# Two graph layers on eight cores: new lists for loads, degrees and own products, and new constants for the planner of slots

## The chip, the cores and the metric

The kernel runs on the 8 cores of one Trainium2 chip, each core with the same program and its own data; no core talks to another. The time is the device time of the slowest core in microseconds. Matrix work runs on TensorE (PE in the rows; PEld is its weight load), elementwise work on VectorE (DVE) and ScalarE (ACT), loads are issued by SyncE (SP), and a few constants come from GpSimd (POOL).

## The reference, cut to what matters

```python
def gnn0(h, adj, weight, bias):            # layer 0, n = 4096 tokens of 128 features
    a = adj + eye(n)
    d = rsqrt(sum(a, axis=1))
    return (d[:, None] * a * d[None, :]) @ (h @ weight) + bias

def gnn1(h, adj, W, B):                    # layer 1
    msg = h @ W + B
    sens = exp(-(1 / adj - 1) ** 2 / (2 * 0.5 * 0.5))
    return where(adj < 1, sens, 0) @ msg

h = maximum(layernorm(x), 0); x = x + gnn0(h, adj, weight0, bias0)
h = maximum(layernorm(x), 0); x = x + gnn1(h, adj, W1, B1)
```

All is float32. `adj` is 4096 x 4096 (64 MB) and not symmetric in its values.

## The kernel before, in words

Each core gives 512 of the 4096 rows of the result ("own" rows, the last ones in the core's numbering), but layer 1 needs layer 0's result of all tokens, so every core computes layer 0 whole and reads all of `adj`.

**Cells.** The 3584 rows that are not own are cut in 14 groups of 256 (`STEPS`), the columns in 16 groups of 256 (`PAIRS`). A cell is one group of rows by one group of columns: 256 KB, 262,144 bytes, two tiles of 128 columns by 256 rows, turned so that TensorE can contract over the columns. A product for a pair of row groups `j` (0 to 6) and a column group `g` multiplies the scaled features `support` of `g` with the cells (2j, g) and (2j+1, g) into a bank of PSUM: two tiles, each as two instructions of 512 columns where the slots of the two cells are less than 32 apart in the right order (line 554), else as four of 256 (line 559).

**Steps.** `support` of a column group g can be scaled only when its tokens' degrees are known, that is, when row group g has been loaded and added up on VectorE. So the work goes in steps. In step s TensorE makes seven products with column group s, and at place `DEGREE_AT[s]` among them the degree sums of row group s+1 (`degree_sums`, line 536), from which ScalarE makes the scale of the next step (`scale_support`). The loads for step s are row group s+1 (16 - s cells, its columns s to 15) and column group s (rows s+2 to 13, 12 - s cells), in groups of up to four cells. `HEADS[s] = (at, count)` orders them: `at` groups of the row, then `count` cells of the column, then the rest of the row, then the rest of the column. Row group 0 (16 cells) comes first of all, so 16, 44, 70, 94, 116, 136, 154, 170 cells have been asked for at the ends of row 0 and of steps 0 to 6.

**Sums.** VectorE adds each row load into `row_part` (lines 856 to 873), folds it (884, 889), and adds the sum over the columns that came earlier (894), which `add_column` collects (909, 912). A slot may be loaded anew when both its product and its sum are through.

**Loaded twice.** A cell with a row below `AGAIN[g]` is added up and dropped, and loaded again before its product; for the last two column groups that is so for all rows.

**Own rows.** The own rows' part of `adj` comes in 8 pieces of 1 MB, four tiles each. Piece p is loaded behind the last load of row group `OWN_LOAD[p]` into the slots 4p to 4p+3; SyncE waits until the products and sums of whatever lies there are through (`wait_slots`, lines 408 and 409), and these slots may hold cells that are used up to the degree sums of `OWN_LOAD[p]`. TensorE multiplies the pieces at the start of step `OWN_PRODUCT[p]` (line 573); VectorE adds them up for the own degrees (line 941), collects the product (998, early or late in the stage by `ACC_EARLY`), and masks them for layer 1 (919). ScalarE and VectorE then make layer 1's weights in stages (729 to 738, 925), with as many tiles a stage as `EDGE_TILES` gives.

**The tail.** After step 13 come degree sums 14 (line 530), the last own pieces, the products of column groups 14 and 15 slab by slab, and the stages of layer 1 (lines 597 to 654).

**The planner.** `place()` runs on the host and gives each cell a slot out of 95. It walks through the loads with a model clock for the memory, TensorE and VectorE (`CELL_TIME`, `PRODUCT_TIME`, `SUM_TIME`, `DEGREE_TIME`, `SCALE_TIME` and three starts), and takes for each load the slots with the least modelled wait, then those whose next duty begins soonest after the cell's last use. `APART` is its price for two cells of a pair that lie wrongly, `SPREAD` for slots with a stride over one, and a load is cut in smaller ones where that waits less (`AT_ONCE`). SyncE issues the loads in this order and waits for each load's slots.

Of the kernel before, what the change touches and what calls it, by code (L numbers as in the profile page):

```python
# [34 lines left out]
STEPS = (N - OWN) // W  # L35
# [31 lines left out]

AGAIN = {10: 1, 12: 1, 13: 2, STEPS: STEPS, STEPS + 1: STEPS}  # L70
OWN_LOAD = [7, 8, 9, 10, 11, 12, 13, 13]
EDGE_TILES = {8: 4, 9: 2, 10: 6, 11: 4, 12: 2, 13: 2, 14: 2, 16: 4, 17: 2, 19: 4}
EDGES_FROM = min(EDGE_TILES)
DEGREE_AT = [2, 5, 4, 4, 5, 5, 6, 6, 6, 3, 4, 3, 2, 5]
OWN_AT = 0
OWN_LATE = 0
HEADS = [(3, 4), (2, 0), (3, 1), (4, 4), (1, 3), (4, 1), (4, 0), (2, 0), (2, 0), (3, 2), (2, 0), (2, 1), (2, 2), (4, 0)]
CONSTS_AT = 9
ROW0_FROM = 3
PROJECT_LAG, LAYER1_LAG, RESIDUAL_LEAD = 2, 3, 1  # L80
ORDER = [0, 1, 2, 3, 4, OTHER, 5, 6]
PLACE = [ORDER.index(j) for j in range(SLABS)]
LAYER1_ORDER = [j for j in range(OTHER) if j != ORDER[-1]] + [OTHER, ORDER[-1]]
ACC_EARLY = (5, 6, 7, 8, 9, 10, 11, 12,)
OWN_PRODUCT = [max(s + OWN_LATE, min(2 * p + 2, STEPS)) for p, s in enumerate(OWN_LOAD)]

CELL_TIME, PRODUCT_TIME, SUM_TIME, DEGREE_TIME, SCALE_TIME = 0.893, 1.751, 0.783, 4.273, 1.211
DMA_START, PE_START, TOKENS_END = 9.27, 30.797, 26.76
APART = 12.109
SPREAD, AT_ONCE = 0.473, 0.014  # L90


class Load:
# [9 lines left out]
def order_of_loads():  # L103

    def groups(kind, line, first, end):
        cells = [(line, n) if kind == "row" else (n, line) for n in range(first, end)]
        return [Load(kind, cells[a:a + GROUP]) for a in range(0, len(cells), GROUP)]

    loads = groups("row", 0, 0, PAIRS)
    for s in range(STEPS):  # L110
        if s + 1 < STEPS:
            row, (at, count) = groups("row", s + 1, s, PAIRS), HEADS[s]
            head = min(s + 2 + count, STEPS)
            loads += row[:at] + groups("column", s, s + 2, head) + row[at:] + groups("column", s, head, STEPS)
        if s + 2 in AGAIN and s + 2 < STEPS:
            loads += groups("again", s + 2, 0, AGAIN[s + 2])
    for r in range(0, max(AGAIN.values()), GROUP):
        for g in range(STEPS, PAIRS):
            loads += groups("again", g, r, min(r + GROUP, AGAIN[g]))
    return loads  # L120


def order_of_products():
# [3 lines left out]
    for s in range(STEPS):  # L127
        for j in range(OTHER):
            if j == DEGREE_AT[s]:
                work.append(("degree", s + 1))  # L130
# [14 lines left out]
def dropped(cell):  # L145

    return cell[0] < AGAIN.get(cell[1], 0)


def place():  # L150
# [16 lines left out]

    own_from = [degree_at[s] for s in OWN_LOAD]
    own_after = [row_end[s] for s in OWN_LOAD]

# [30 lines left out]
    def free_until(slot):  # L201

        if slot < OWN_SLOTS:
            return own_from[slot // per_piece]
        if slot >= BASE:
            return degree_at[STEPS]
        if EDGE0 <= slot < XB0:
            return degree_at[EDGES_FROM]
        return degree_at[STEPS - 1] if XB0 <= slot < XB0 + XB else len(used_up)

    def fits(cell, slot, n, held):

        if slot >= BASE and n <= row_end[last_group(slot)]:
            return False
        if not held:
            if slot < OWN_SLOTS:
                return n <= own_after[slot // per_piece]
            if EDGE0 <= slot < XB0:
                return n <= row_end[EDGES_FROM]
            return not XB0 <= slot < XB0 + XB or n <= row_end[STEPS - 1]  # L220
        if used_up[cell] >= free_until(slot):
            return False

        if MSG0 <= slot < EDGE0:
            return cell[1] < STEPS or PLACE[cell[0] // 2] <= PLACE[slot - MSG0] + PROJECT_LAG
        return cell[1] < STEPS or slot >= XB0 + XB

    def apart(cell, slot):

        other = slot_of.get((cell[0] ^ 1, cell[1]))  # L230
        return other is not None and not 0 < (slot - other) * (1 if cell[0] % 2 else -1) < 32
# [9 lines left out]
    def rated(cell, kind, n):  # L241
# [3 lines left out]
        return [None if use[x] >= len(product_end) or not fits(cell, x, n, held) else  # L245
                free_until(x) - end + (APART if held and apart(cell, x) else 0) for x in range(SLOTS)]

# [49 lines left out]
def graph_layers():  # L297
# [22 lines left out]
    with ExitStack() as ctx:  # L320
# [85 lines left out]
        def wait_slots(eng, slots):  # L406

            eng.wait_ge(summed, sums_through(max(last_load[x] for x in slots)))
            eng.wait_ge(multiplied, max(free_after[x] for x in slots))
# [21 lines left out]
        own_steps = sorted(set(OWN_PRODUCT))  # L431
        own_behind = {s: max([rows[s][-1]] + columns[s - 1][-1:], key=number.get) for s in set(OWN_LOAD)}

        def edges_of(time, lag):


            begun = sum(n for t, n in EDGE_TILES.items() if t < time - lag)
            return range(begun // EDGE_T, (begun + EDGE_TILES.get(time - lag, 0)) // EDGE_T)

# [4 lines left out]
        def _(sp):  # L444
            for j in range(SLABS):
                sp.dma_start(xt[j], xt_d[j]).then_inc(xt_in[j], 16)  # L446
            for turn, load in enumerate(loads):
# [21 lines left out]
                for p in range(PIECES):  # L469
                    if load is own_behind[OWN_LOAD[p]]:  # L470
                        wait_slots(sp, range(p * OWN_SLOTS // PIECES, (p + 1) * OWN_SLOTS // PIECES))
# [351 lines left out]
        def _(dve):  # L823
            def refine(done, base, seed, square_of, tmp, out):

                dve.tensor_tensor(tmp, seed, seed, ALU.mult).then_inc(done, 1)
                dve.wait_ge(done, base + 1)
                dve.tensor_tensor(tmp, tmp, square_of, ALU.mult).then_inc(done, 1)
                dve.wait_ge(done, base + 2)
                dve.tensor_scalar(tmp, tmp, -0.5, 1.5, ALU.mult, ALU.add).then_inc(done, 1)  # L830
                dve.wait_ge(done, base + 3)
                dve.tensor_tensor(out, seed, tmp, ALU.mult).then_inc(done, 1)
# [100 lines left out]
            def add_own(p):  # L933

                dve.wait_ge(own_in[p], 16)
                for k in range(p * PIECE_K, (p + 1) * PIECE_K):
                    if k == 1:
                        dve.tensor_tensor(own_sum[:, :], own[:, 0, :], own[:, 1, :], ALU.add).then_inc(own_summed, 1)
                    elif k > 1:
                        dve.wait_ge(own_summed, k - 1)  # L940
                        dve.tensor_tensor(own_sum[:, :], own_sum[:, :], own[:, k, :], ALU.add).then_inc(own_summed, 1)  # L941
# [49 lines left out]
            def add_own_products(s):  # L991
                n = own_steps.index(s)
                dve.wait_ge(own_multiplied, n + 1)
                if n == 0:
                    dve.tensor_copy(own_acc[:, :], bank[OTHER][:, :]).then_inc(own_out, 1)
                    return
                dve.wait_ge(own_out, n)
                dve.tensor_tensor(own_acc[:, :], own_acc[:, :], bank[OTHER][:, :], ALU.add).then_inc(own_out, 1)
# [10 lines left out]
            for n in range(TRIOS):  # L1009
# [3 lines left out]
                                .rearrange("p (t f) -> p t f", f=D + 1)).then_inc(support_raw, 1)  # L1013
                if ROW0_FROM <= n < ROW0_FROM + len(rows[0]):
                    sum_row(rows[0][n - ROW0_FROM], 0)
            for load in rows[0][max(TRIOS - ROW0_FROM, 0):]:
                sum_row(load, 0)
# [3 lines left out]
            for s in range(STEPS + 1):  # L1021
                for load in (x for x in summable if s and (x in columns[s - 1] or s < STEPS and x in rows[s])):
# [4 lines left out]
                    if load is rows[1][0]:  # L1027
                        dve.wait_ge(seed0_ready, 1)
                        refine(newton0, 0, vseed[:, :], var[:, :], vtmp[:, :], rstd0[:, :])
                    if load is rows[s][-1] and s - 1 in own_steps and s - 1 in ACC_EARLY:  # L1030
                        add_own_products(s - 1)
                for p in range(PIECES):
                    if OWN_LOAD[p] == s - 1:
                        add_own(p)
                if s - 1 in own_steps and s - 1 not in ACC_EARLY:
                    add_own_products(s - 1)
# [66 lines left out]
```

## Time and profile before

| what | value |
|---|---|
| median of 3 runs | 352.87 us (352.56 to 356.23) |
| profiled execution, its own time | 354.01 us |
| its span, slowest core (0) | 352.5 us |
| spans of the 8 cores | 346.2 to 352.5 us |
| TensorE busy | 316.1 us (90%) |
| VectorE busy | 250.3 us (71%) |
| ScalarE busy | 147.8 us (42%) |
| moved | 80.52 MB, 228 GB/s over the span |

The span runs from the first to the last instruction of a core; the profiled execution's own time holds 1.5 us more that lie around it. TensorE's instructions overlap, so a busy TensorE may still run at half its clock; the granted clock tells that.

### The profile page before, as it was taken

How to read it: one execution, taken by the hardware profiler on the slowest of the kernel's cores; microseconds unless marked ns; L12 is line 12 of the kernel's file. 1: busy time of each engine (PE TensorE's matmuls, PEld its weight loads, DVE VectorE, ACT ScalarE, POOL GpSimd, SP SyncE). 2: the span in 40 equal slices, each digit the busy share in tenths (PEclk: the TensorE clock that was granted, in tenths of full speed). 3: DMA queues.
4: the chain of work that ended last, by engine and by line, in shares of the span. 5: the costliest groups of instructions: out<-in, count | busy, mean ns of one | idle time of the engine just before them, and what ended most of it. 6: DMA issues, size and time to landing. Idle time of an engine off the chain costs nothing.

```text
span 352.5 us, 4766 instructions; the slowest of 8 cores (346.2 to 352.5 us)
## 1 busy us (share of the span) xinstructions
PE 316.1 (90%) x1140; PEld 191.4 (54%) x1140; DVE 250.3 (71%) x432; ACT 147.8 (42%) x352; POOL 2.8 (1%) x20
## 2 busy tenths in 40 slices
PE   4994583996869899889999899999999999999997
PEld 2874341464425654546464566566774666556664
DVE  0189956979597959657989899989633886884541
ACT  3332230031203023030307925999739648849500
POOL 3000000000000000000000000000000000000000
PEclk9999699699969999999999999999999999999999
DMA  8999999999998899798997739173999410100000
GB/s 175 321 331 350 338 334 347 333 337 338 317 341 290 271 319 315 258 304 285 326 323 250 235 123 306 54 269 95 289 315 350 149 58 30 33 0 0 2 0 31
DMA packets 20666, 80.52 MB, mean 228 GB/s; under 512 B 2208, under 2 KB 2976, under 8 KB 15008
## 3 DMA queue, kind: packets, MB, share of 16 engines
q1 hardware_dynamic: 19632, 79.18, 68.2%
q10 hardware_dynamic: 1008, 1.05, 1.0%
q8 instruction: 10, 0.16, 0.2%
q14 instruction: 16, 0.13, 0.2%
HBM read 79.95 MB, written 0.26 MB: 228 GB/s over the span
## 4 chain that ended last, share of the span: by engine, by line
PE 41%; DMA 29%; DVE 17%; issue 7%; ACT 3%; SPq 2%; DVEq 1%; ACTq 0%
DMA store<-adj_cells 29%; PE bank L554 15%; PE bank L559 11%; PE bank L634 5%; PE bank L573 5%; DVE row_part L863 4%; DVE store L919 2%; DVE store L909 2%; DVE row_part L873 2%; PE bank L624 1%; SPq L468 1%; DVE row_part L884 1%; PE bank L645 1%; ACT store L732 1%; SPq L446 1%
## 5 line engine op out<-in xcount | busy, mean ns | idle before, releaser
L554 PE MATMUL bank<-store,support 128*128 128x512 f32 x300 | 142.6, 616 | 13.0 <-DMA store<-adj_cells 12.9
L554 PEld LDWEIGHTS bank<-store,support 128*128 128x128 f32 x300 | 57.5, 197 | 75.3 <-issue 74.3
L559 PE MATMUL bank<-store,support 128*128 128x256 f32 x296 | 70.6, 387 | 8.8 <-DMA store<-adj_cells 4.5
L559 PEld LDWEIGHTS bank<-store,support 128*128 128x128 f32 x296 | 56.7, 194 | 26.6 <-issue 20.0
L863 DVE TENSOR_TENSOR row_part<-row_part,store 128x1024 f32<-128x1024 f32 x40 | 49.0, 1225 | 19.6 <-DMA store<-adj_cells 16.6
L695 ACT ACTIVATE degree<-bank 128x2 f32<-128x2 f32 (+1 forms) x15 | 2.5, 169 | 138.5 <-PE bank L536 133.2
L573 PE MATMUL bank<-store,support 128*128 128x512 f32 x64 | 28.7, 593 | 1.0 <-DMA store<-adj_own 1.0
L634 PE MATMUL bank<-store 128*128 128x512 f32 x56 | 25.1, 594 | 0.0
L925 DVE TENSOR_TENSOR store<-store 128x1024 f32<-128x1024 f32 x16 | 19.2, 1222 | 8.2 <-ACT store L734 8.1
L941 DVE TENSOR_TENSOR own_sum<-own_sum,store 128x512 f32<-128x512 f32 x30 | 20.7, 691 | 5.2 <-DMA store<-adj_own 2.8
L912 DVE TENSOR_TENSOR store<-store 128x256 f32<-128x256 f32 (+3 forms) x28 | 22.0, 787 | 2.9
L909 DVE TENSOR_TENSOR store<-store 128x256 f32<-128x256 f32 (+3 forms) x28 | 21.9, 781 | 0.8 <-DMA store<-adj_cells 0.8
L573 PEld LDWEIGHTS bank<-store,support 128*128 128x128 f32 x64 | 12.1, 190 | 15.4 <-issue 15.2
L919 DVE SCALAR_TENSOR_TENSOR store<-store 128x1024 f32<-128x1024 f32 x16 | 19.0, 1219 | 0.0
L732 ACT ACTIVATE store<-store,tiny 128x1024 f32<-128x1024 f32 x16 | 18.2, 1137 | 0.0
L729 ACT ACTIVATE store<-store 128x1024 f32<-128x1024 f32 x16 | 16.8, 1049 | 2.8 <-issue 1.8
L734 ACT ACTIVATE store<-store 128x1024 f32<-128x1024 f32 x16 | 16.9, 1058 | 1.5
L730 ACT ACTIVATE store<-store 128x1024 f32<-128x1024 f32 x16 | 16.7, 1045 | 0.0
L738 ACT ACTIVATE store<-store 128x1024 f32<-128x1024 f32 x16 | 16.1, 1042 | 0.0
L634 PEld LDWEIGHTS bank<-store 128*128 128x128 f32 x56 | 10.2, 190 | 10.7 <-issue 10.7
L873 DVE TENSOR_TENSOR row_part<-row_part,store 128x512 f32<-128x512 f32 x20 | 13.8, 692 | 2.0
L491 PE MATMUL bank<-store,centre 128*128 128x512 f32 x16 | 10.8, 777 | 4.4 <-POOL from_rest_centred L818 4.4
(98 smaller groups left out, 295.2 us busy)
## 6 DMA issues: line engine op xcount, KB each, us to landing
store<-adj_cells SPq DMA_DIRECT2D x38, 1024.0 KB, 14.5
store<-adj_cells SPq DMA_DIRECT2D x46, 256.0 KB, 9.8
store<-adj_own SPq DMA_DIRECT2D x8, 1024.0 KB, 7.1
store<-adj_cells SPq DMA_DIRECT2D x10, 768.0 KB, 11.7
store<-adj_cells SPq DMA_DIRECT2D x14, 512.0 KB, 10.6
store<-x_turned SPq DMA_DIRECT2D x8, 256.0 KB, 6.5
store<-x_tiles SPq DMA_DIRECT2D x5, 256.0 KB, 2.5
store<-x_tiles ACTq DMA_DIRECT2D x3, 256.0 KB, 11.4
```

Of the source, the lines that this page charges most:

```text
L554: last = pe.matmul(bank[j][:, :].rearrange("p (h w) -> p h w", w=W), support[:, k, 0:D], cut, start=first, stop=False, skip_group_check=True)
L559: last = pe.matmul(bank[j][:, half], support[:, k, 0:D], store[:, slot, a, :], start=first and n == 0, stop=False, skip_group_check=True)
L573: last = pe.matmul(bank[OTHER][:, :], support[:, k, 1:D + 1], own[:, k, :], start=k == pieces[0] * PIECE_K, stop=k == (pieces[-1] + 1) * P ...
L634: pe.matmul(bank[0][:, :], message[:, k, :], own[:, k, :], start=n == 0 and t == 0, stop=False, skip_group_check=True)
L732: act.activation(t, t, ACT.Ln, bias=tiny[:, :]).then_inc(edge_log, 1)
L863: add = dve.tensor_tensor(pair, pair, c[:, at:at + 2], ALU.add)
L873: add = dve.tensor_tensor(half[0], half[0], c[:, at], ALU.add)
L909: dve.tensor_tensor(out, out, c[:, :, 0, :], ALU.add).then_inc(col_added, 1)
L912: dve.tensor_tensor(out, out, c[:, :, 1, :], ALU.add).then_inc(summed, 1)
L919: dve.scalar_tensor_tensor(edge_tiles(q), edge_tiles(q), 1.0, edge_tiles(q), ALU.is_lt, ALU.mult).then_inc(masked, 1)
L925: dve.tensor_tensor(edge_tiles(q), edge_tiles(q), recip[q % RECIPS], ALU.mult).then_inc(divided, 1)
L941: dve.tensor_tensor(own_sum[:, :], own_sum[:, :], own[:, k, :], ALU.add).then_inc(own_summed, 1)
```

## The change

The lists and constants at the head of the file get new values; no function changes.

```diff
-AGAIN = {10: 1, 12: 1, 13: 2, STEPS: STEPS, STEPS + 1: STEPS}
-OWN_LOAD = [7, 8, 9, 10, 11, 12, 13, 13]
-EDGE_TILES = {8: 4, 9: 2, 10: 6, 11: 4, 12: 2, 13: 2, 14: 2, 16: 4, 17: 2, 19: 4}
+AGAIN = {11: 1, 12: 2, STEPS: STEPS, STEPS + 1: STEPS}
+OWN_LOAD = [7, 8, 9, 11, 12, 12, 13, 13]
+EDGE_TILES = {8: 4, 9: 2, 10: 2, 11: 4, 12: 4, 13: 2, 14: 2, 15: 2, 16: 2, 17: 2, 18: 2, 19: 4}
-DEGREE_AT = [2, 5, 4, 4, 5, 5, 6, 6, 6, 3, 4, 3, 2, 5]
+DEGREE_AT = [2, 4, 3, 4, 4, 4, 5, 5, 6, 4, 6, 6, 4, 4]
-HEADS = [(3, 4), (2, 0), (3, 1), (4, 4), (1, 3), (4, 1), (4, 0), (2, 0), (2, 0), (3, 2), (2, 0), (2, 1), (2, 2), (4, 0)]
+HEADS = [(3, 4), (4, 4), (2, 4), (3, 4), (1, 3), (3, 0), (3, 4), (3, 0), (2, 0), (2, 2), (2, 2), (3, 2), (3, 2), (4, 0)]
-ROW0_FROM = 3
+ROW0_FROM = 1
-ACC_EARLY = (5, 6, 7, 8, 9, 10, 11, 12,)
+ACC_EARLY = (5, 6, 7, 8, 9, 10, 11,)
-CELL_TIME, PRODUCT_TIME, SUM_TIME, DEGREE_TIME, SCALE_TIME = 0.893, 1.751, 0.783, 4.273, 1.211
-DMA_START, PE_START, TOKENS_END = 9.27, 30.797, 26.76
-APART = 12.109
-SPREAD, AT_ONCE = 0.473, 0.014
+CELL_TIME, PRODUCT_TIME, SUM_TIME, DEGREE_TIME, SCALE_TIME = 0.808, 1.441, 0.598, 1.446, 3.401
+DMA_START, PE_START, TOKENS_END = 3.474, 43.475, 5.593
+APART = 15.298
+SPREAD, AT_ONCE = 0.09, 0.003
```

With the new `OWN_LOAD`, `OWN_PRODUCT` goes from 7, 8, 9, 10, 11, 12, 14, 14 to 7, 8, 9, 11, 12, 12, 14, 14.

## Rows read from the trace of the kernel before

**Rows 1.** The page, part 2, slowest core: busy tenths in 40 slices of 8.8 us.

```profile
PE   4994583996869899889999899999999999999997
```

**Rows 2.** Spans and mean granted clock of the cores.

```profile
core 0: 352.5 us, clock 0.971
...
core 2: 346.2 us, clock 0.961
```

**Rows 3.** Stretches of core 0: busy time (instructions) by engine, clock, DMA share, GB/s.

```profile
core 0: us, PE busy (x) PEld busy (x) DVE busy (x) ACT busy (x) POOL busy (x), PEclk, DMA share, GB/s
...
70.00:80.00 10.00, 9.66 (x35) 5.83 (x33) 7.65 (x9) 2.95 (x14) 0.00 (x0) 1.00 1.00 338
...
110.00:120.00 10.00, 9.12 (x34) 6.01 (x33) 7.72 (x8) 0.20 (x1) 0.00 (x0) 1.00 0.80 261
...
140.00:150.00 10.00, 8.88 (x29) 5.34 (x29) 6.84 (x9) 0.06 (x1) 0.00 (x0) 1.00 0.76 254
...
320.00:330.00 10.00, 10.00 (x47) 6.17 (x45) 4.34 (x12) 7.50 (x11) 0.00 (x0) 1.00 0.00 0
```

**Rows 4.** TensorE in order of time: start, duration, instructions, idle before and its releaser.

```profile
62.34 6.49 PE L554 MATMUL bank<-store,support 128*128 128x512 f32 x8 [6.21 <-DMA store<-adj_cells]
...
82.69 1.96 PE L559 MATMUL bank<-store,support 128*128 128x256 f32 x8 [3.03 <-DMA store<-adj_cells]
...
100.39 6.24 PE L554 MATMUL bank<-store,support 128*128 128x512 f32 x8 [4.96 <-DMA store<-adj_cells]
...
120.02 1.97 PE L559 MATMUL bank<-store,support 128*128 128x256 f32 x8 [0.90 <-DMA store<-adj_cells]
...
131.95 1.97 PE L559 MATMUL bank<-store,support 128*128 128x256 f32 x8 [0.56 <-DMA store<-adj_cells]
134.53 1.96 PE L554 MATMUL bank<-store,support 128*128 128x512 f32 x4 [0.61 <-DMA store<-adj_cells]
...
148.45 3.67 PE L554 MATMUL bank<-store,support 128*128 128x512 f32 x8 [1.12 <-DMA store<-adj_cells]
151.96 0.50 PE L536 MATMUL bank<-ones,row_sum 128*128 128x1 f32 x4
...
155.30 3.67 PE L573 MATMUL bank<-store,support 128*128 128x512 f32 x8 [1.02 <-DMA store<-adj_own]
...
197.01 0.58 PE L536 MATMUL bank<-ones,row_sum 128*128 128x1 f32 x4 [1.06 <-DVE own_acc L998]
...
207.86 1.89 PE L559 MATMUL bank<-store,support 128*128 128x256 f32 x8
209.59 5.31 PE L554 MATMUL bank<-store,support 128*128 128x512 f32 x12
214.74 0.50 PE L536 MATMUL bank<-ones,row_sum 128*128 128x1 f32 x4
```

**Rows 5.** TensorE's waits from 115 us on, cores 2 and 6: total, times, longest.

```profile
core 2 of [0, 1, 2, 3, 4, 5, 6, 7], span 346.2 us
engine line waited for: us in total, times, longest us
PE bank L554 <- DMA store<-adj_cells: 0.9, 1, 0.9
...
core 6 of [0, 1, 2, 3, 4, 5, 6, 7], span 351.4 us
engine line waited for: us in total, times, longest us
PE bank L559 <- DMA store<-adj_cells: 2.7, 1, 2.7
PE bank L554 <- DMA store<-adj_cells: 1.1, 1, 1.1
PE bank L536 <- DVE own_acc L998: 0.9, 1, 0.9
```

**Rows 6.** VectorE in order of time: row 3's sum, and the last own sums.

```profile
83.12 0.43 DVE L894 TENSOR_TENSOR row_sum<-row_sum,store 128x256 f32<-128x256 f32 x1 [0.17 <-DVE row_sum L889]
...
252.98 3.08 DVE L941 TENSOR_TENSOR own_sum<-own_sum,store 128x512 f32<-128x512 f32 x4 [0.52 <-DMA store<-adj_own]
```

**Rows 7.** SyncE's issues of own pieces: one in time order, and their time to landing.

```profile
241.69 0.82 SPq L472 DMA_DIRECT2D store<-adj_own  x2
...
DMA to landing us min/median/max: 6.6/7.1/12.8
```

**Rows 8.** The page, part 5: one of ScalarE's five instructions for a group of edges.

```profile
L732 ACT ACTIVATE store<-store,tiny 128x1024 f32<-128x1024 f32 x16 | 18.2, 1137 | 0.0
```

## The prediction

> **What bounds the kernel now.** I read the busy tenths first, then the spans of the cores, then stretches of ten microseconds, then TensorE's instructions in order of time with what ended each gap. The profiled execution took 354.01 us, 352.5 of it span; the median of the runs is 352.87. I make the sum against the span and take the same difference off the median.
>
> TensorE is busy through the last 150 us [rows 1], where the memory is nearly idle [rows 3]. So the end stands at "the last moment when TensorE had to wait, plus all products left", and the change can gain only waits. The price of a product comes from three rows: eight 256-column instructions start at 207.86 and the next begins at 209.59; twelve of 512 columns run from there to 214.74 [rows 4]. Four instructions of 512 columns take 1.72 us, eight of 256 take 1.73. A product of two cells (I call it an item) is thus 1.72 us whether the planner put its cells a stride apart or not. That settles a large part of the diff: the price APART cannot move TensorE's time in either direction beyond 0.01 us an item.
>
> The gaps are of two kinds. Up to about 110 us the memory runs at 338 GB/s [rows 3], and TensorE waits for cells: 6.21 us before 62.34, 3.03 before 82.69, 4.96 before 100.39 [rows 4]. A cell is 262,144 bytes, so 0.78 us at that rate. After the first and the third of these gaps the eight instructions behind them took 6.49 and 6.24 us instead of 3.44, half speed; after the second they ran at full speed [rows 4]. From 110 us the rate sags, 261 GB/s in 110 to 120 and 254 in 140 to 150 [rows 3]: loads that wait for a slot. In that region the slowest core has six more gaps: 0.90, 0.56, 0.61 and 1.12 us for cells, 1.02 for the first own piece, 1.06 before the degree sums at 197.01 [rows 4], 5.27 us in all. Core 2, with the same program, has 0.9 us there, and its span is 346.2 instead of 352.5 [rows 2, 5]; core 6, at 351.4, has 3.8 us of waits for cells there and 0.9 for the vector engine [rows 5]. So these gaps explain most of what separates the slowest core from the quickest.
>
> **The lists, part by part.** From the two loop functions the order of cells follows by counting. HEADS differs in ten places, but most give the same list, since a count of rows at or above the groups that a row has means "whole row first". The order changes in steps 2, 3 and 5 alone.
>
> Step 2: cells (4..7, 2) come after 8 cells of row 3 instead of 14 and one more. The product that waited 3.03 us before 82.69 needs cell (5, 2), which was the 19th cell of its step and is now in the 12th: 7 x 0.78 = 5.5 us sooner, so that gap goes. But DEGREE_AT[2] goes from 4 to 3, and row 3 now ends with the 18th cell instead of the 15th. Its sum was ready at 83.12 + 0.43 = 83.55 [rows 6]; three cells more and the two additions for the column ahead of it make about 86. TensorE would be there at 79.7 + 1.72 = 81.4, and waits some 4.6 us: the gap changes its cause and grows. The degree then stands near 86.2, where it stood, with one item more behind it.
>
> Step 3: cell (5, 3) is in the 16th cell instead of the 17th, 0.8 us sooner. TensorE, one item behind from step 2, waits about 2.7 us instead of 4.96. A gap of 3.03 us left full speed behind it and gaps of 4.96 and 6.21 did not [rows 4], so the half-speed stretch probably moves from 100 us to the wait before degree 3, where slack of 2.7 us takes up most of it. That is up to 3 us gained at the end of step 3, and it isn't kept: the product at 120.02 waits for cell (9, 4), the 135th, whatever was gained, and row 5's sum ends about 0.6 us after that. With DEGREE_AT[4] from 5 to 4, TensorE waits for the sum instead: 0 to 0.6 us more, swallowed like the rest by the waits at 131.95 and later.
>
> The Trainium skill, "TensorE: Matmul & The Clock Gate", part 1, says that the array's clock is gated by half once the array has been idle and comes back after sustained work. It speaks against a longer wait before degree 3. The half-speed rows above agree; by the rule the wait costs 1.7 to 3 us more where it stands, and the sum is the same, since both ends are ahead of the wait for cell (9, 4).
>
> Step 5: the head of one cell is gone. Cell (7, 5) was the 12th of its step, and comes now with the group that ends at the 15th, 2.3 us later; cell (9, 5), the 16th, comes 0.8 us sooner. The product that waited 0.56 at 131.95 waits longer, the one at 134.53 not at all: +0.9 us at that place if the memory keeps its pace, and this is before the wait at 148.45, which swallows it.
>
> Degrees: a degree later in its step gives the row's sum more time and the scaling less. The scaling takes ScalarE 2.95 us, all its work between 70 and 80 us [rows 3]. The least cover in the new list is one item and an own product (DEGREE_AT of 6 in steps 8, 10, 11, each followed by own products): 1.72 + 3.43 = 5.15 us. Enough, so zero; without that cover it would be 2.95 - 1.72 = 1.2 us each. DEGREE_AT[9] from 3 to 4 gives the sum awaited at 197.01 one item more, 1.72 against 1.06: **-1.06 us**. DEGREE_AT[6] from 6 to 5 puts two items between degree 7 (151.96) and the own product that waited 1.02 us at 155.30; its load can be released by an item earlier: **-1.02 us**, if the slots come free as early.
>
> Own loads: pieces 3 and 4 move a step back, and their products to steps 11 and 12, where they stand one item behind a degree at place 6. A piece's slots may be held until that degree. The last three with this layout, in steps 7 to 9, cost 1.02, 0 and 0 us, a mean of 0.34. For two of them **+0.7 us**. The upper bound: landing takes at least 6.6 us [rows 7]. Issued one item ahead of the degree, TensorE arrives 1.72 + 0.36 + 1.72 = 3.8 us later, a stall of 2.8 us; issued only at the degree, 4.5. The lower bound is zero, since a product can't start before TensorE gets there. What queues behind the waiting load on SyncE is row 12 or 13; row 12 has an own product and six items (13.7 us) before its degree, so nobody feels it. For row 13 it is 2 pieces of products and four items, also 13.7 us, against 3 MB of loads (9.3 us at 338 GB/s) and some 4 us of sums: just enough.
>
> The Trainium skill, "DMA: Bandwidth & Descriptors", section "Anatomy of one DMA", fits a load (from another issuing path) with 2.0 us plus bytes over 436 GB/s: an estimate of 4.4 us for a piece of 1 MB, and a stall of 0.6 instead of 2.8. The measured 6.6 decides.
>
> Degree 14: from degree 13 there were ten items, now seven, 12.0 us. Pieces 6 and 7 were issued at 241.69, and their sums ended at 252.98 + 3.08 = 256.06 [rows 6, 7], 14.4 us later. Issued 1.7 us before degree 13, as now, they end within 0.3 us of need: 0 to 2 us, I take 0 beside the mean above.
>
> The rest: one cell fewer is loaded twice (32 to 31), 0.78 us of a memory with room. ROW0_FROM 1 lets row 0 be added as it lands, but the copies then come after it on VectorE; TensorE's first degree moves by under 0.5 us, ahead of waits for cells. One group of edges more falls into the last seven stages: on ScalarE five instructions of about 1.1 us [rows 8], in stretches where it has 2.5 us of 10 free [rows 3]: 0 to 1 us, taken as 0.
>
> Slots: all constants of the planner change, so nearly every cell may get another slot. What it does to the four waits for cells (0.90 + 0.56 + 0.61 + 1.12 = 3.2 us) the trace can't show. It can be 3.2 gained, or as much lost. I take half, **-1.6 us**: core 2, where the memory was quicker, loses nearly nothing with the old slots.
>
> Sum: -1.06 - 1.02 + 0.7 - 1.6 = -3.0 us; 349.5 span, **349.9 us** as a median.
>
> **Rivals.** (a) All waits after 110 us go, as on core 2, and the 2 us that the memory lost in 110 to 120 (10 us x (338 - 261)/338 = 2.3) come back: 352.87 - 5.3 - 2 = 345.6; with the waits alone 347.6. For it: core 2. Against it: cell (9, 4) is bound by bytes, not slots. (b) The waits only change places, because arrival and not the plan sets them; the steps 2, 3 and 5 are swallowed: 352. For it: each gain I worked out before 120 us is lost at the next wait for cells. (c) Slower: pieces 3 and 4 are held by cells used just before their degree. The planner prefers a slot whose next duty begins soonest after the cell's last use, so this is natural. It decides once a piece's load is issued less than 6.6 us before TensorE reaches its product; two stalls of 2.8 us to 4.5 us, less the 2.1 us of sure gains: 356.4 to 359.8.
>
> **How the numbers follow.** This kernel's measurement tells about 1% from no change, 3.5 us. Chances: my forecast 0.40 (348.3 to 351.5), (a) 0.25, (b) 0.20, (c) 0.15. Faster by over 1% needs less than 349.34: all of (a) and two fifths of the forecast, 0.41. Slower by over 1% needs more than 356.4: most of (c), 0.13. Within 1%: 0.46. The range leaves a tenth out on either side: 345.6 to 356.4.
>
> **What would show it.** Right: the gap before 82.69 is gone and one of about 4.6 us stands before degree 3, ended by VectorE; the gap near 100 is shorter and full speed follows; no gap at degree 10 and hardly one at the first own product. Wrong: gaps of over 1.5 us before the own products of steps 11 and 12 or before degree 14, or gaps for cells between 120 and 150 us that sum to more than 3.2 us on the slowest core. Should TensorE wait anywhere after 200 us for more than 1 us, the claim that the tail is fixed fails.

## The result, and the profile after

The changed kernel takes 352.73 us (median of 20 runs, 351.54 to 357.62); the kernel before, run beside it, 354.39 (352.56 to 356.23). The ratio is 0.9966, 95% interval 0.9950 to 0.9981: 0.34% faster, about 1.2 us. Forecast were 3.0 us, 0.84%. So the sign was right, the time is in the range, and the size is less than half of what I said. The run of 357.62 us fell in a slower state that some executions of any kernel show; the ratio and the means below leave such runs out.

Spans of the profiled execution by core:

```profile
core: us from the first to the last instruction, mean granted TensorE clock
core 0: 349.3 us, clock 0.961
...
core 6: 345.3 us, clock 0.965
core 7: 350.0 us, clock 0.941
```

The slowest core fell from 352.5 to 350.0 [rows 2], but its mean clock fell too, to 0.941; and the mean of the eight spans fell by less, from 349.5 to 348.1. The page's busy tenths of core 7, TensorE and its granted clock:

```profile
PE   5993678892999699999999999999999999999997
...
PEclk9996669897699879999999999999999999999999
```

Against [rows 1], TensorE has no slice under 9 from the fifteenth on: the dents between 120 and 200 us (slices 17, 18 and 20) are gone. In exchange the tenth slice (79 to 87 us) falls from 6 to 2 and the fourteenth (114 to 122 us) from 8 to 6, and in slices 14 and 15 the clock sags.

TensorE in order of time, core 7 (the columns are those of [rows 4]):

```profile
62.96 6.83 PE L554 MATMUL bank<-store,support 128*128 128x512 f32 x12 [2.93 <-DMA store<-adj_cells]
...
78.68 1.88 PE L554 MATMUL bank<-store,support 128*128 128x512 f32 x4
86.91 0.98 PE L536 MATMUL bank<-ones,row_sum 128*128 128x1 f32 x4 [6.35 <-DVE row_sum L894]
87.75 9.80 PE L554 MATMUL bank<-store,support 128*128 128x512 f32 x16
...
105.47 0.58 PE L536 MATMUL bank<-ones,row_sum 128*128 128x1 f32 x4 [1.04 <-DVE row_sum L894]
...
116.31 1.88 PE L554 MATMUL bank<-store,support 128*128 128x512 f32 x4
120.83 0.98 PE L536 MATMUL bank<-ones,row_sum 128*128 128x1 f32 x4 [2.64 <-DVE row_sum L894]
121.67 3.76 PE L559 MATMUL bank<-store,support 128*128 128x256 f32 x8
125.22 2.92 PE L554 MATMUL bank<-store,support 128*128 128x512 f32 x4
...
154.66 3.60 PE L573 MATMUL bank<-store,support 128*128 128x512 f32 x8
...
196.82 0.50 PE L536 MATMUL bank<-ones,row_sum 128*128 128x1 f32 x4
...
245.31 0.58 PE L536 MATMUL bank<-ones,row_sum 128*128 128x1 f32 x4 [0.54 <-DVE own_acc L998]
```

What to see: the gap before 82.69 of [rows 4] is gone, and one of 6.35 us stands before degree 3 (86.91), ended by VectorE's row sum. The gap near 100 is now 1.04 us before degree 4, also for a row sum. Degree 5 waits 2.64 us for row 5's sum, and the product behind it takes 3.76 us instead of 1.9: half speed, as [rows 4] shows it at 62 and 100 us. That this is the clock is told by the granted clock of core 7 between 120 and 130 us, the third number from the end of this row, 0.66:

```profile
120.00:130.00 10.00, 9.17 (x25) 6.62 (x26) 7.77 (x10) 3.04 (x14) 0.00 (x0) 0.66 1.00 329
```

From there to the end TensorE waits once for over 0.5 us; its first own piece (154.66) and degree 10 (196.82) wait for nothing. VectorE shows why degree 3 is late, with one column load added between the row's:

```profile
77.83 1.23 DVE L909 TENSOR_TENSOR store<-store 128x1024 f32<-128x1024 f32 x1 [0.85 <-DMA store<-adj_cells]
79.16 1.23 DVE L912 TENSOR_TENSOR store<-store 128x1024 f32<-128x1024 f32 x1
80.89 3.88 DVE L863 TENSOR_TENSOR row_part<-row_part,store 128x1024 f32<-128x1024 f32 x3 [0.50 <-DMA store<-adj_cells]
...
86.33 0.43 DVE L894 TENSOR_TENSOR row_sum<-row_sum,store 128x256 f32<-128x256 f32 x1 [0.17 <-DVE row_sum L889]
```

The sum ends at 86.76; before it ended at 83.55 [rows 6].

The slowest core is another one each time, so I made the account over all eight. One instant is common to all versions: the start of the first product of step 5 (no own piece comes before it, and the work behind it is the same in the versions below but for the moment of degree 5). From the instructions in order of time of each core, with means over the cores:

| kernel | first product of step 5 | from there to the end | TensorE's gaps over 0.45 us in that part | mean span |
|---|---|---|---|---|
| before | 125.5 | 224.0 | 2.5 | 349.5 |
| changed | 128.1 | 220.0 | 0.2 | 348.1 |

So the change loses 2.6 us up to this instant and gains 4.0 behind it. Of the 4.0, 2.3 are gaps over 0.45 us that vanished: 1.8 before the tail, and one of 0.47 in the tail of every core. The tail as a whole took 1.25 us less on all eight cores, so 0.8 beyond that gap; before, TensorE waited there twice:

```profile
302.21 1.02 PE L615 MATMUL bank<-share,store 128*128 128x1 f32 x8 [0.48 <-ACT store L758]
...
310.40 1.13 PE L624 MATMUL bank<-weight,store 128*128 128x128 f32 x8 [0.20 <-DVE var L979]
```

The same two places after the change, without a gap:

```profile
300.34 0.95 PE L615 MATMUL bank<-share,store 128*128 128x1 f32 x8
...
308.13 1.14 PE L624 MATMUL bank<-weight,store 128*128 128x128 f32 x8
```

From the first line-601 instruction (275.47 before, 274.23 after) to the start of the line-645 products (346.27, 343.75) are 70.80 us before and 69.52 after for the same instructions. The remaining 0.9 of the 4.0 us I can't place.

This account is of one execution of each kernel, and the changed kernel's has the lowest mean span of its twenty runs (348.1). Over all these runs it is 349.1 us, and 348.6 in the twelve runs of the repetition below, beside which the kernel before has 349.1. So the mean core gains 0 to 0.5 us. Most of the 1.2 us is a smaller spread: the slowest core lay 2.7 to 3.4 us above the mean core before and lies 2.2 to 2.3 us above it now.

### The profile page after: what moved, and what is told of

It is laid out like the page before. It is cut to its first block, busy times and chain, and to the rows that moved or that the text cites. A ratio compares the mean times of both kernels' runs of the same rounds, so it can differ in the third digit from the quotient of the medians.

```text
span 350.0 us, 4680 instructions; the slowest of 8 cores (345.3 to 350.0 us)
## 1 busy us (share of the span) xinstructions
PE 319.2 (91%) x1132; PEld 193.1 (55%) x1132; DVE 247.3 (71%) x419; ACT 147.9 (42%) x352; POOL 2.8 (1%) x20
## 4 chain that ended last, share of the span: by engine, by line
PE 61%; DMA 22%; DVE 9%; SPq 4%; issue 3%; DVEq 0%
PE bank L554 26%; DMA store<-adj_cells 22%; PE bank L559 12%; PE bank L634 7%; PE bank L573 6%; DVE row_part L863 5%; SPq L468 3%; PE bank L624 2%; PE bank L601 2%; PE bank L615 2%; DVE own_sum L941 1%; PE bank L536 1%; PE bank L645 1%; SPq L446 1%; DVE row_part L884 1%
## 5 line engine op out<-in xcount | busy, mean ns | idle before, releaser
L554 PE MATMUL bank<-store,support 128*128 128x512 f32 x308 | 148.1, 626 | 2.9 <-DMA store<-adj_cells 2.9
L554 PEld LDWEIGHTS bank<-store,support 128*128 128x128 f32 x308 | 61.2, 203 | 68.4 <-issue 67.2
L863 DVE TENSOR_TENSOR row_part<-row_part,store 128x1024 f32<-128x1024 f32 x46 | 56.3, 1225 | 24.6 <-DMA store<-adj_cells 21.3
L559 PE MATMUL bank<-store,support 128*128 128x256 f32 x280 | 68.7, 395 | 3.9 <-ACT support L718 3.9
L559 PEld LDWEIGHTS bank<-store,support 128*128 128x128 f32 x280 | 55.0, 198 | 20.7 <-issue 14.0
L573 PE MATMUL bank<-store,support 128*128 128x512 f32 x64 | 28.4, 592 | 0.0
L912 DVE TENSOR_TENSOR store<-store 128x1024 f32<-128x1024 f32 (+3 forms) x26 | 21.7, 835 | 2.7
L909 DVE TENSOR_TENSOR store<-store 128x1024 f32<-128x1024 f32 (+3 forms) x26 | 21.5, 828 | 1.3 <-DMA store<-adj_cells 1.3
L536 PE MATMUL bank<-ones,row_sum 128*128 128x1 f32 x56 | 9.1, 266 | 14.6 <-DVE row_sum L894 10.0
L536 PEld LDWEIGHTS bank<-ones,row_sum 128*128 128x128 f32 x56 | 9.6, 228 | 20.9 <-issue 20.7
L573 PEld LDWEIGHTS bank<-store,support 128*128 128x128 f32 x64 | 12.2, 190 | 14.5 <-issue 14.4
L856 DVE TENSOR_TENSOR row_part<-store 128x1024 f32<-128x1024 f32 x10 | 12.2, 1220 | 10.7 <-DMA store<-adj_cells 10.7
```

The source lines that it names most:

```text
L536: last = pe.matmul(bank[DEG_BANK][:, k:k + 1], row_sum[:, s % 2][:, tile_cols(t)], ones[:, 0:1], start=True, stop=True)
L554: last = pe.matmul(bank[j][:, :].rearrange("p (h w) -> p h w", w=W), support[:, k, 0:D], cut, start=first, stop=False, skip_group_check=True)
L559: last = pe.matmul(bank[j][:, half], support[:, k, 0:D], store[:, slot, a, :], start=first and n == 0, stop=False, skip_group_check=True)
L573: last = pe.matmul(bank[OTHER][:, :], support[:, k, 1:D + 1], own[:, k, :], start=k == pieces[0] * PIECE_K, stop=k == (pieces[-1] + 1) * P ...
L863: add = dve.tensor_tensor(pair, pair, c[:, at:at + 2], ALU.add)
L909: dve.tensor_tensor(out, out, c[:, :, 0, :], ALU.add).then_inc(col_added, 1)
```

## The experiments

Each ran in five rounds beside the kernel before; ratios are to that kernel, which had medians of 353.5 to 354.4 us. Where a kernel has one or two lines more, the line numbers in its rows are higher by that.

**Theory A**: the new plan takes the late waits away, and part of that gain is lost again at degree 5, by the wait and by the half clock behind it. **Rival B**: arrival of cells fixes that moment whatever the places. **Rival C**: the lists and not the slots took the late waits away.

**The places of degree 5 and degree 3.** Slots and loads are planned with the changed kernel's lists and stay as they are; only TensorE's order is altered afterwards.

```diff
     loads, work, slot_of, free_after, last_load = place()
+    work = order_of_products([2, 4, 3, 4, 5, 4, 5, 5, 6, 4, 6, 6, 4, 4])   # degree 5 later
+    # with degree 3 later: [2, 4, 4, ...]; both: [2, 4, 4, 4, 5, 4, ...]
```

> The changed kernel (ratio 0.9966 to the kernel before) with degree sums 5 back at place 5 of step 4, every slot and every load left as the changed kernel has them. Theory A: of the gain, 2 to 3 us are lost at degree 5, where TensorE waits 2.6 to 3.7 us for row 5's sum and then works 3.4 to 6.8 us at half clock; with one more product ahead of the degree the wait shrinks to 1 to 2 us and the half clock behind it goes on most cores: ratio 0.988 to 0.993. Rival B: arrival of cell (9, 4) sets this moment, so the wait changes its name and nothing else: ratio 0.995 to 0.998.

Measured: 351.85 us, 0.9928 (0.9901 to 0.9955).

> The changed kernel with degree sums 3 back at place 4 of step 2 and nothing else altered. Theory A: TensorE's wait before degree 3 falls from 5 to 7 us to 3 to 5 us; the product gained is given back in front of degree 5, which stays where row 5's sum ends (120.1 to 121.7 us on the eight cores before): ratio 0.995 to 0.999, as the changed kernel. Rival D: the long wait costs time to the end: ratio 0.990 to 0.994.

Measured: 351.84 us, 0.9941 (0.9911 to 0.9971).

> As e1, and degree sums 3 back at place 4 of step 2 as well. Theory A: the 5 to 7 us wait before degree 3 falls to 3.5 to 5 us, but what it frees is given back at the next wait for a sum or a cell before 121 us, so the ratio is that of e1 within 0.002. Rival D: the half clock behind the long wait before degree 3 costs time to the end: 0.004 better than e1.

Measured: 351.12 us, 0.9921 (0.9892 to 0.9950), the lowest of all, though not to be told from degree 5 later alone. Degree 5 later, the slowest core (1):

```profile
118.58 1.97 PE L560 MATMUL bank<-store,support 128*128 128x256 f32 x8 [1.72 <-DMA store<-adj_cells]
120.39 0.50 PE L537 MATMUL bank<-ones,row_sum 128*128 128x1 f32 x4
...
131.33 1.97 PE L560 MATMUL bank<-store,support 128*128 128x256 f32 x8 [1.38 <-DMA store<-adj_cells]
```

The wait for the sum is gone, a shorter one for cell (9, 4) is in its place, and full speed follows on seven of eight cores. The next wait is the one for cell (7, 5) that I had worked out for the new order of step 5. Degree 3 later shortened the wait before degree 3 to 2.6 to 4.1 us and left that before degree 5 (1.1 to 4.5 us); its ratio lies between the two bands, and its interval reaches into both. In its profiled execution nothing moved at degree 5 or behind it, as the account below shows, which speaks for theory A; the mean over all its runs, further below, doesn't quite.

**Spare products in the wait.** The wait stays, and TensorE works through it.

```diff
+    for _ in range({5: 12}.get(s, 0)):          # the second run: {3: 24, 5: 12}
+        pe.matmul(bank[DEG_BANK][:, 2 * P:3 * P], support[:, 0, 0:D], ident[:, :], start=True, stop=True)
     pe.wait_ge(row_folded, sum(folds(n) for n in range(s + 1)))
```

> The changed kernel with twelve spare products of 128 columns (ident as the moving side, 2.7 us by the rows of line 601) ahead of degree sums 5, into columns of the bank that nobody reads. They fill the wait of 2.6 to 3.7 us for row 5's sum and change nothing else. Theory A: the wait stays and its half clock goes, which is worth 1.7 us on most cores and 3.4 on two: ratio 0.990 to 0.994. Rival E: the wait itself is the loss and the half clock behind it is made up later: ratio 0.995 to 0.998. If the sum is ready before the spare products are through, they cost up to 1 us: 0.998 to 1.000.

Measured: 350.55 us, 0.9942 (0.9910 to 0.9974). Its slowest core (4):

```profile
117.36 2.84 PE L534 MATMUL bank<-ident,support 128*128 128x128 f32 x24
120.64 0.58 PE L538 MATMUL bank<-ones,row_sum 128*128 128x1 f32 x4 [0.44 <-DVE row_sum L896]
121.08 1.97 PE L561 MATMUL bank<-store,support 128*128 128x256 f32 x8
```

The product behind the degree takes 1.97 us instead of 3.76, and the granted clock is 1.00 from 115 to 130 us. From degree 5 to degree 6 are seven items on either kernel: 12.5 to 13.0 us on all eight cores here, 14.2 to 14.3 us on five cores of the changed kernel and 15.7 and 15.8 on two, 12.6 on the one where the clock stayed up.

> As the run with spare products ahead of degree sums 5 (ratio 0.9942), and 24 spare products (5.3 us) ahead of degree sums 3 too. They take the half clock away from 83 to 93 us, 3 to 5 us of TensorE's time. Theory A: that time goes into longer waits for the sums of rows 4 and 5, and the ratio stays within 0.002 of 0.9942. Rival D: it is kept, 0.985 to 0.990.

Measured: 351.59 us, 0.9944 (0.9914 to 0.9974): no more than the first, so what half speed costs before 100 us is swallowed in this kernel. On its slowest core (3):

```profile
81.70 5.52 PE L534 MATMUL bank<-ident,support 128*128 128x128 f32 x48
87.06 0.51 PE L538 MATMUL bank<-ones,row_sum 128*128 128x1 f32 x4
87.42 7.11 PE L556 MATMUL bank<-store,support 128*128 128x512 f32 x16
...
99.95 3.67 PE L556 MATMUL bank<-store,support 128*128 128x512 f32 x8 [1.97 <-DMA store<-adj_cells]
105.27 0.58 PE L538 MATMUL bank<-ones,row_sum 128*128 128x1 f32 x4 [1.65 <-DVE row_sum L896]
```

Sixteen instructions take 7.11 us instead of 9.80, and a wait for cells that the changed kernel's core 7 did not have follows.

> The changed kernel unaltered, beside the runs of this call: ratio 0.995 to 0.998 by every theory.

Measured: 352.36 us, 0.9977 (0.9953 to 1.0002), beside the first of the two.

The account of above for these versions, means over the eight cores of the profiled executions:

| kernel | first product of step 5 | from there to the end | gaps in that part | mean span |
|---|---|---|---|---|
| changed, again | 129.1 | 220.1 | 0.1 | 349.2 |
| degree 5 later | 124.7 | 222.9 | 2.0 | 347.6 |
| degree 3 later | 127.9 | 220.2 | 0.2 | 348.1 |
| both later | 124.6 | 222.4 | 1.9 | 346.9 |
| spare products at 5 | 126.1 | 220.9 | 0.6 | 346.9 |
| spare products at 3 and 5 | 126.3 | 221.2 | 0.7 | 347.5 |

Theory A's part on degree 5 holds in the traces: with degree 5 at its old place the instant comes 3.4 us sooner than in the changed kernel (4.4 sooner than in its repetition), and with the wait kept and the clock held up, 2.0 (3.0) sooner. But TensorE then runs into cells, own pieces and vector work again, 0.6 to 2.0 us of gaps, so a part is given back. Rival B falls: the moment moved. Degree 5 itself starts at 120.1 to 121.3 us, in the mean over the cores, in all the kernels here; what follows it differs.

The ratios' intervals overlap (0.9901 to 0.9955, 0.9910 to 0.9974, against 0.9950 to 0.9981), since a ratio goes by the slowest core. The mean span of the eight cores scatters less. Here it is over all runs, with the kernel before run beside each (standard error of a difference 0.1 to 0.2 us):

| kernel | runs | mean span | kernel before | difference |
|---|---|---|---|---|
| changed, again | 12 | 348.6 | 349.1 | -0.5 |
| degree 5 later | 6 | 347.3 | 349.3 | -2.0 |
| degree 3 later | 12 | 347.7 | 349.1 | -1.4 |
| both later | 6 | 347.2 | 349.3 | -2.1 |
| spare products at 5 | 12 | 347.0 | 349.1 | -2.1 |
| spare products at 3 and 5 | 11 | 347.5 | 349.1 | -1.6 |

So the half clock behind degree 5 has a price that reaches the end: with the wait kept and only the clock held up, the mean core ends 1.6 us sooner. Rival E falls. Degree 3 later alone gains 0.9 us on the changed kernel, which rival D expected and theory A didn't; on top of degree 5 later it gains nothing, and spare products before degree 3 gain nothing on top of those before degree 5. In its profiled execution two cores wait only 1.1 and 1.4 us before degree 5 and keep full speed behind it. Whether that is how the 0.9 us comes about is open.

**Constants and lists apart.**

```diff
-CELL_TIME, PRODUCT_TIME, SUM_TIME, DEGREE_TIME, SCALE_TIME = 0.808, 1.441, 0.598, 1.446, 3.401
+CELL_TIME, PRODUCT_TIME, SUM_TIME, DEGREE_TIME, SCALE_TIME = 0.893, 1.751, 0.783, 4.273, 1.211
 ...                              # and the other seven numbers; the second run is the reverse
```

> The changed kernel's lists with the planner's nine constants, APART, SPREAD and AT_ONCE of the kernel before: only the slots and the cuts of loads are undone. Theory A: the new slots took away the waits for cells after 120 us (5.3 us on the slowest core before); with the old constants some of them come back and the slowest core shows 2 to 5 us of gaps between 120 and 200 us: ratio 1.000 to 1.010. Rival C: the lists (later degrees, later own pieces) took them away, the slots are of no account: ratio 0.995 to 0.998.

Measured: 362.04 us, 1.0237 (1.0196 to 1.0277), worse than either theory allowed.

> The kernel before with the new planner constants alone, lists as before. Theory A: most of the 5.3 us of gaps after 120 us go, and since degree 5 stands at place 5 there, no 3 us wait with half clock comes before it: ratio 0.985 to 0.993, better than the whole change. Rival C: without the lists the constants bring nothing: ratio 0.998 to 1.005.

Measured: 357.80 us, 1.0116 (1.0080 to 1.0151). I was wrong on both sides: new lists with old constants are 2.4% slower than the kernel before, old lists with new constants 1.2% slower. Neither half alone gives the gain, so theory A's part on the constants falls, and rival C too. But each version plans the slots anew, so these two don't tell what either half does inside the changed kernel. The waits of the first, slowest core (6), from 100 us on:

```profile
PE bank L536 <- DVE row_sum L894: 4.6, 2, 3.6
PE bank L573 <- DMA store<-adj_own: 4.6, 2, 4.1
PE bank L536 <- DVE own_acc L995: 1.7, 1, 1.7
```

On all eight cores TensorE waits for an own piece at the start of step 11, 2.8 to 5.9 us. That is rival (c) of the prediction, as the next pair shows.

**Own lists and HEADS undone, one at a time, in the changed kernel.**

```diff
-OWN_LOAD = [7, 8, 9, 11, 12, 12, 13, 13]      # EDGE_TILES and ACC_EARLY with it
+OWN_LOAD = [7, 8, 9, 10, 11, 12, 13, 13]
```

In this kernel `wait_slots` also skips slots that nothing was loaded into.

> The changed kernel with OWN_LOAD, EDGE_TILES and ACC_EARLY of the kernel before: pieces 3 and 4 load and multiply a step earlier. Degree, order and planner's constants stay. If the later pieces are what frees slots for cells, TensorE gets waits for cells of 1 to 4 us in steps 8 to 11: ratio 1.000 to 1.010. If the later pieces are of no account, the ratio is that of the changed kernel, 0.995 to 0.998. The forecast's term for them (0.7 us lost) would make it 0.993 to 0.996.

Measured: 361.64 us, 1.0259 (1.0216 to 1.0303).

> The changed kernel with HEADS of the kernel before: the order of loads of steps 2, 3 and 5 undone, and the slots planned anew for it. Row 3 then ends with the 15th cell of its step instead of the 18th, and degree 3 stands at place 3 still: its wait falls from 5 to 7 us to 2 to 5 us. By theory A this is given back before degree 5, and the ratio stays within 0.003 of the changed kernel's. Rival F: the new order of loads is worth 2 us or more: ratio over 1.001.

Measured: 363.32 us, 1.0288 (1.0246 to 1.0331), where theory A had forecast almost no change. The wait there did fall, to 3.3 to 4.8 us, and is now for the cells of the product ahead of degree 3. It is given back before degree 5, as theory A has it: step 5 begins at 128.6 us in the mean, as in the changed kernel. The loss comes behind that, since a plan made anew for other lists put cells elsewhere: all eight cores wait 2.8 to 5.2 us for an own piece at the start of step 9, here the slowest (5), and six of them 1.0 to 1.7 us more before degree 10:

```profile
184.97 1.96 PE L554 MATMUL bank<-store,support 128*128 128x512 f32 x4
192.16 5.62 PE L573 MATMUL bank<-store,support 128*128 128x512 f32 x8 [5.23 <-DMA store<-adj_own]
```

The same in the kernel with old own lists, slowest core (3), TensorE and then SyncE:

```profile
217.72 0.50 PE L536 MATMUL bank<-ones,row_sum 128*128 128x1 f32 x4
218.09 1.96 PE L554 MATMUL bank<-store,support 128*128 128x512 f32 x4
225.43 6.13 PE L573 MATMUL bank<-store,support 128*128 128x512 f32 x8 [5.38 <-DMA store<-adj_own]
```

```profile
217.97 0.33 SPq L472 DMA_DIRECT2D store<-adj_own  x1
```

The load goes out 0.25 us after degree 11 starts: its slots were held by a cell used in the last product before the degree. It lands 7.3 us later, TensorE stands 5.38 us, and the eight own instructions then take 6.13 instead of 3.60. All eight cores have this wait, 2.8 to 5.4 us. To test the mechanism I kept this kernel's slots and loads and moved only the own products.

```diff
-            if j == OWN_AT and s in OWN_PRODUCT:
+            if j == own_at and s in OWN_PRODUCT:       # own_at = 2 for TensorE's order, the plan with 0
```

> The kernel with the old own lists (ratio 1.0259, with waits of 2.8 to 5.4 us for the own piece at the start of step 11, whose load went out only after degree 11), slots and loads unaltered, but with every own product two products later in its step. Rival (c) of the prediction as the cause there: two products are 3.4 us of cover, the wait falls to 0 to 2 us, and its half clock with it: ratio 1.010 to 1.018. If the wait had another cause: 1.024 to 1.028.

Measured: 358.19 us, 1.0122 (1.0080 to 1.0163). No core has a wait over 0.8 us for the piece any more, and the slowest core gains. Other waits came in its place: all eight cores now wait three times for ScalarE's scale, 1.55, 1.66 and 1.76 us, so the mean span falls only from 356.1 to 355.1. On the slowest core (4):

```profile
PE bank L555 <- ACT support L719: 3.3, 2, 1.8
PE bank L537 <- DVE row_sum L895: 3.2, 1, 3.2
PE bank L560 <- ACT support L719: 1.7, 1, 1.7
PE bank L537 <- DVE own_acc L999: 1.3, 1, 1.3
```

> The kernel with degrees 3 and 5 later (ratio 0.9921) and its own products two products later in their steps: the waits of 0.5 to 1.5 us for own pieces at 151 and 165 us that some cores show there go. Theory A: 0.989 to 0.992, the best of all. If vector work behind the own products (they are collected later, and degree sums wait for that) takes their place: 0.993 to 0.998.

Measured: 356.18 us, 1.0075 (1.0046 to 1.0104), slower than the kernel before, by the same three waits, which I hadn't named for either: on all eight cores 1.55, 1.65 and 1.79 us, the first of them here on core 4:

```profile
183.52 0.50 PE L537 MATMUL bank<-ones,row_sum 128*128 128x1 f32 x4
183.88 1.96 PE L555 MATMUL bank<-store,support 128*128 128x512 f32 x4
187.39 3.67 PE L555 MATMUL bank<-store,support 128*128 128x512 f32 x8 [1.55 <-ACT support L719]
```

With the own product moved, only one item is left between a degree at place 6 and the product that needs its scale. The prediction had priced the loss of this cover at 1.2 us each, and had named the cover; I took it away in both experiments without adding it up.

## Why the prediction missed, point by point

- **The price of an item** (1.72 us, apart or not) held: the changed kernel has 308 and 280 instructions of the two forms instead of 300 and 296, and its full-speed steps last as before.
- **Step 2** came out as written in kind and larger in size: gap before 82.69 gone, 4.6 us forecast before degree 3, 5.0 to 7.4 measured. The end of row 3's sum moved by 3.2 us, not 2.5, and on core 7 TensorE came 0.8 us sooner.
- **Step 3**: the half-speed stretch moved from 100 us to behind degree 3. Of the wait of 2.7 us that I forecast in step 3 core 7 shows none, and 1.04 before degree 4. That half speed behind degree 3 is swallowed is shown by the 24 spare products.
- **Degree 5, the step that failed.** I wrote that TensorE "waits for the sum instead: 0 to 0.6 us more, swallowed like the rest by the waits at 131.95 and later". The first half forgot the clock. TensorE waits 2.6 to 3.7 us before degree 5 on the eight cores, since it arrives earlier and with one item fewer ahead of it, and seven of the eight work at half clock behind that, 1.7 or 3.2 us more between degrees 5 and 6. The place alone costs little, as I said: with the spare products step 5 begins 0.6 us later than before (126.1 against 125.5), and the half clock adds 2.0 to that (3.0 against the repetition). In the prediction I had applied the half-speed rows to degree 3 and not to degree 5, and I took from core 0 that a gap of 3.03 us leaves full speed. On other cores the same trace of before says otherwise; core 2, 2.78 us and then half speed:

```profile
81.26 3.36 PE L559 MATMUL bank<-store,support 128*128 128x256 f32 x8 [2.78 <-DMA store<-adj_cells]
```

  The second half is wrong too: the later waits that should have swallowed the loss are those that I took off in another term of the same sum. Booked as gone, they could not hide anything. Measured: 2.6 us lost by the start of step 5 (3.6 in the repetition), where my sum had 0.
- **The late waits.** I took off 1.06 + 1.02 + 1.6 and added 0.7. On the slowest core they went from 5.27 us to 0.54 (degree 5 apart), more than forecast, and the later own pieces cost nothing. But the mean core had only 2.1 us of them behind the start of step 5 (core 2 nearly nothing, [rows 5]): the profiled slowest core overstated what there was to gain.
- **The tail**: forecast 0 to 1 us lost by one group of edges more, measured 1.25 gained. That goes with `EDGE_TILES` (and with `OWN_LOAD` and `ACC_EARLY`, which were never moved without it): the two versions of the changed kernel with the old list of edges show the gap of 0.48 us ahead of the line-615 instructions again, 0.45 to 0.48 us on seven and on eight cores, and no version with the new list has it. So it seems to be the moment of ScalarE's work on edges that counts, more than its amount; I didn't test that by itself.
- **Rival (c)** didn't happen in the change and happened in three of the experiments. Its price was a little low: 2.8 to 4.5 us forecast for the piece, 2.8 to 5.9 measured, and on core 3, shown above, half speed behind it.
- **Degree 14** waits for nothing on any core, as forecast, but not for the reason given: on core 7 pieces 6 and 7 go out at 224.3 and 228.9 us, over 16 us before degree 13 (245.31), and not 1.7.
- **The sum**, for the profiled executions: +2.6 (forecast 0), -1.8 of gaps (forecast -3.0 with the own pieces), -1.25 in the tail (forecast 0), and -0.9 that I can't place give the measured -1.4 us in mean span. Over all runs it is 0 to -0.5 in mean span, beside -1.2 in the times of the slowest core. That the mean core came out faster at all depends on the tail and on the unplaced 0.9, which no term of mine had; the right sign is in part luck.

Open: why old constants with new lists, and new constants with old lists, are slower by 1 to 3%; and what `AGAIN`, `ROW0_FROM` and `EDGE_TILES` do, which were never undone alone. The traces name the waits that appear (own pieces above all), not a rule by which the planner falls into them.

## What to carry to other kernels

When several terms of a forecast lie one behind the other in time, follow one clock through them: a loss may not be called hidden by a wait that the same forecast removes. Look at the gaps of all cores and not of the slowest alone, take what a wait of a given length brings from all cores too, and price a wait on TensorE of some 3 us with the slow clock behind it. Compare variants by the mean core over many runs where the slowest core scatters too much. A plan fitted to its lists is one piece: test parts of the order on top of fixed slots, since planning anew tests another plan. Moving work off one wait may uncover the chain that it covered, so write down what each piece of work hides before moving it.

## What the runs showed of the hardware

The granted clock fell after gaps that I had thought harmless. In [rows 4] a gap of 3.03 us left full speed; here 2.64 us before degree 5 didn't (3.76 us for one item), while core 6 of the same execution kept full speed behind 3.48 us (granted clock 1.00 from 120 to 130 us):

```profile
120.09 0.58 PE L536 MATMUL bank<-ones,row_sum 128*128 128x1 f32 x4 [3.48 <-DVE row_sum L894]
120.52 1.97 PE L559 MATMUL bank<-store,support 128*128 128x256 f32 x8
```

So a single gap of about 3 us decides nothing, and it must be carried as a chance. Products on unused columns during the wait held the clock up on all eight cores (1.97 us for the same item). The Trainium skill, "TensorE: Matmul & The Clock Gate", part 1, has the clock gated by half after idling; the traces agree on its two levels.

In the kernel with old own lists the piece of 1 MB that TensorE waits for at the start of step 11 landed 4.7 to 4.9 us after its issue on the four even cores and 6.0 to 7.3 us on the four odd ones, which issued it later. The 6.6 us of [rows 7] was the least of core 0 alone. The slowest landing, 7.3 us, stands against the 4.4 us that I estimated from the Trainium skill, "DMA: Bandwidth & Descriptors", section "Anatomy of one DMA"; the measurement decides here too, and on the even cores it is within 0.6 us of the estimate.
